# A branch hint on the jump back of TensorE's attention loop, in a language-model tower on one core

## Chip, cores and metric

One NeuronCore of a Trainium2 chip runs the whole kernel. The metric is the device time of one execution in microseconds, the median of several.

## What is computed

Token embedding and 16-head attention, then a bidirectional Mamba block and a low-rank feed-forward block, each on a layer norm and with a residual. The change touches the attention alone:

```python
def _L0_tok_ref(x, emb, wq, bq, wk, bk, wv, bv, wo, bo):
    B, S = x.shape                       # 2, 2048; 16 heads of width 16
    h = emb[x]
    def heads(w, b):
        p = h @ w + b
        return p.reshape(B, S, N_HEADS, D_K).transpose(0, 2, 1, 3)
    Q, K, V = (heads(wq, bq), heads(wk, bk), heads(wv, bv))
    score = jnp.einsum('bhsd,bhtd->bhst', Q, K) / jnp.sqrt(jnp.float32(D_K))
    attn = jax.nn.softmax(score, axis=-1)
    o = jnp.einsum('bhst,bhtd->bhsd', attn, V)
    o = o.transpose(0, 2, 1, 3).reshape(B, S, D_MODEL)
    return o @ wo + bo

h = _L0_tok_ref(...)
h = h + _L0_attn_ref(_layernorm(h), ...)   # Mamba, forward and backward
h = h + _L0_ffn_ref(_layernorm(h), ...)
```

## The kernel before

Four stages follow one another: projections, attention, Mamba, and the output with the feed-forward block. Attention works on 8 groups of 4 heads, each group in 4 chunks of 512 queries. For a chunk TensorE interleaves three kinds of matmul: scores for the row maxima of a later chunk (`a_ps_m`, reduced by VectorE), turned scores (`a_ps_s`, exponentiated by ScalarE) and the products with the values (`a_ps_o`). The engines are ordered by semaphores, and every engine runs its own instruction stream with its own loops. On TensorE and ScalarE, group 0 is written out, a loop of three iterations takes groups 1 to 6 in pairs, and group 7 is written out behind it. On TensorE the chunks of a group are unrolled, so one iteration of the loop holds eight chunks; ScalarE has a loop over chunks within it.

Of the kernel before, what the change touches and what calls it, by code (L numbers as in the profile page):

```python
# [19 lines left out]
G = B * H // HG  # L20
# [212 lines left out]
def attention(nc, sem, q_scr, k_scr, v_all, o_scr):  # L233
# [6 lines left out]
    with ExitStack() as ctx:  # L240
# [70 lines left out]
            body(G - 2, 0, False)  # L311
            body(G - 1, 1, True)

        def groups_first(eng, body):

            body(0, 0, True, False)
            with eng.Fori(0, (G - 2) // 2) as i:
                body(i * 2 + 1, 1, False, False)
                body(i * 2 + 2, 0, False, False)
            body(G - 1, 1, False, True)  # L320

        with nc.Block() as block:
# [99 lines left out]
            def _(pe):  # L422
# [89 lines left out]
                def body(g, buf, first, last):  # L512
# [3 lines left out]
                    for c in range(NC):  # L516
                        chunk(g, buf, c, buf if c else None if first else 1 - buf, following[c + 1], following[c + 2],
                              following[c + 1] is not None)
                groups_first(pe, body)

                pe.wait_ge(exped, ONE + G * NC * ITEMS)
                for t in range(NT - LAG, NT):
# [4 lines left out]
            def _(act):  # L527
# [29 lines left out]
                def body(g, buf, first, last):  # L557
# [3 lines left out]
                    if last:  # L561
                        chunk(g, NC - 1, False, False)
                groups_first(act, body)
                copy_out(G * NC)

# [1135 lines left out]
```

## Time and profile before

| what | value |
|---|---|
| times of three runs | 3516.77, 3485.39, 3500.11 us (median 3500.11) |
| span of the profiled execution | 3515.5 us |
| TensorE matmul busy | 3302.5 us (94%), 25249 instructions |
| VectorE, ScalarE, GpSimd busy | 83%, 78%, 42% |
| all instructions | 72417 |
| instruction queues q8 and q14 | 212 packets, 3.47 MB; 96 packets, 0.78 MB |

The page gives the profiled execution no time beside its span; of the three times, the slowest lies nearest to it. The page's 40 slices are 87.9 us each. Attention fills the slices from about 195 to 1500 us:

```profile
## 2 busy tenths in 40 slices
PE   7699999999999999977999999999999999988798
PEld 4333333333333333335788888888888888876565
DVE  2689999889989999733599999999999999999322
ACT  2168888878878888832799999999899999998344
POOL 3100000000000000000588899898888899899200
PEclk9779999999989999978999999999999999999999
```

Each digit is a share of a slice in tenths: the busy share of an engine, or, in the row PEclk, the clock that TensorE was granted, of full speed.

### The profile page before, as it was taken

The numbers are of one execution on the slowest core, as the hardware profiler recorded it, in microseconds if no ns is written. First come the engines' busy times: TensorE is split into PE (matmuls) and PEld (weight loads), VectorE is DVE, ScalarE is ACT, GpSimd is POOL, SyncE is SP. The second block draws the span as 40 slices with busy tenths as digits, with TensorE's granted clock in tenths as the row PEclk, the third lists the DMA queues.
The fourth block names the chain that finished last, engine by engine and source line by source line (L and its number), as shares of the span: only waits on it lengthen the run. The fifth ranks groups of instructions, "written<-read, shape, count | busy, mean of one in ns | idle before, by whom it ended". The sixth has DMA issues, their size and how long they took to land. (4 is left out here: it accounts for less than half of the span.)

```text
span 3515.5 us, 72417 instructions
## 1 busy us (share of the span) xinstructions
PE 3302.5 (94%) x25249; PEld 2130.5 (61%) x25249; DVE 2910.4 (83%) x2827; ACT 2743.3 (78%) x4665; POOL 1476.2 (42%) x1379
## 2 busy tenths in 40 slices
PE   7699999999999999977999999999999999988798
PEld 4333333333333333335788888888888888876565
DVE  2689999889989999733599999999999999999322
ACT  2168888878878888832799999999899999998344
POOL 3100000000000000000588899898888899899200
PEclk9779999999989999978999999999999999999999
DMA  5430202020211200032111111111111111112431
GB/s 175 111 39 5 41 5 41 7 39 15 32 24 22 36 10 5 5 88 99 37 50 62 66 61 67 64 55 66 53 58 67 61 61 61 57 48 94 136 114 54
DMA packets 94140, 192.57 MB, mean 55 GB/s; under 512 B 16805, under 2 KB 31941, under 8 KB 92297
## 3 DMA queue, kind: packets, MB, share of 16 engines
q1 hardware_dynamic: 82616, 174.28, 18.0%
q10 hardware_dynamic: 9680, 9.84, 0.9%
q0 software_dynamic: 1536, 4.20, 0.6%
q8 instruction: 212, 3.47, 0.4%
q14 instruction: 96, 0.78, 0.1%
HBM read 136.64 MB, written 51.12 MB: 53 GB/s over the span
## 5 line engine op out<-in xcount | busy, mean ns | idle before, releaser
L1215 POOL TENSOR_TENSOR m_g<-m_hs,m_cb 128x512 f32<-128x512 f32 x1024 | 1303.8, 1294 | 194.9 <-PE m_ps_y L1247 87.7
L575 DVE TENSOR_REDUCE a_mx<-a_ps_m 128x2 f32<-128x1024 f32 x1024 | 1242.5, 1224 | 92.9 <-PE a_ps_m L433 73.1
L551 ACT ACTIVATE a_probs<-a_ps_s 128x512 f32<-128x512 f32 x2048 | 1110.6, 596 | 207.4 <-PE a_ps_s L463 156.4
L1347 DVE TENSOR_TENSOR_SCAN m_hs<-m_da,m_carry,m_ps_x 128x512 f32<-128x512 f32 x768 | 938.5, 1262 | 41.4 <-PE m_ps_x L1235 33.1
L433 PE MATMUL a_ps_m<-a_k,a_q 48*128 48x512 f32 x2048 | 773.2, 470 | 34.5 <-DMA a_q<-q_scr 20.0
L463 PE MATMUL a_ps_s<-a_q,a_k 50*128 50x512 f32 x2048 | 773.0, 458 | 12.9 <-issue 5.6
L1307 ACT ACTIVATE m_da<-m_delta,m_a_cur 128x512 f32<-128x512 f32 x1024 | 716.1, 713 | 0.2
L470 PE MATMUL a_ps_o<-a_probs,a_v 128*32 128x256 f32 x8192 | 669.4, 399 | 11.7 <-ACT a_o L538 8.3
L1235 PE MATMUL m_ps_x<-m_ident,m_bu 128*128 128x128 f32 x4096 | 628.5, 276 | 50.0 <-DVE m_hs L1347 35.6
L1292 ACT ACTIVATE m_bu<-m_dut,m_bt 128x512 f32<-128x512 f32 x832 | 593.3, 714 | 67.1 <-PE m_ps_x L1235 67.0
L1247 PE MATMUL m_ps_y<-m_ident,m_g 128*128 128x128 f32 x4096 | 618.0, 274 | 0.6 <-POOL m_g L1215 0.6
L1235 PEld LDWEIGHTS m_ps_x<-m_ident,m_bu 128*128 128x128 f32 x4096 | 481.2, 141 | 190.7 <-issue 90.3
L463 PEld LDWEIGHTS a_ps_s<-a_q,a_k 50*128 50x128 f32 x2048 | 316.6, 189 | 452.2 <-ACT a_probs L551 302.4
L407 POOL TENSOR_TENSOR a_neg_rows<-a_neg_col,a_neg_rows 16x128 fp32r<-16x128 f32 x32 | 14.3, 448 | 1250.1 <-ACT a_neg_rows L532 1250.1
L1247 PEld LDWEIGHTS m_ps_y<-m_ident,m_g 128*128 128x128 f32 x4096 | 482.7, 141 | 1.0 <-POOL m_g L1215 1.0
L470 PEld LDWEIGHTS a_ps_o<-a_probs,a_v 128*32 128x32 f32 x8192 | 164.1, 109 | 387.2 <-issue 220.4
L433 PEld LDWEIGHTS a_ps_m<-a_k,a_q 48*128 48x128 f32 x2048 | 311.0, 193 | 55.7 <-DVE a_mx L575 33.9
L1347 DVE TENSOR_TENSOR_SCAN m_hs<-m_da,m_ps_x 128x512 f32<-128x512 f32 x256 | 300.0, 1205 | 32.8 <-PE m_ps_x L1235 18.7
L841 PE MATMUL m_ps_a<-m_xh,m_taps 128*128 128x256 f32 x768 | 199.1, 380 | 1.2 <-ACT m_xh L881 0.8
L1328 DVE TENSOR_SCALAR m_bu<-m_dut,m_bt 128x512 f32<-128x512 f32 x192 | 188.4, 981 | 0.0
L823 PE MATMUL m_ps_a<-m_xn,m_win 128*128 128x256 f32 x512 | 140.2, 386 | 10.4 <-ACT m_xh L881 5.3
L828 PE MATMUL m_ps_a<-m_win,m_xn 128*128 128x256 f32 x512 | 143.5, 386 | 3.2 <-DVE m_delta L951 2.9
(142 smaller groups left out, 2405.8 us busy)
## 6 DMA issues: line engine op xcount, KB each, us to landing
m_cb<-c_scr SPq DMA_DIRECT2D x128, 512.0 KB, 3.7
y_scr<-m_ysb SPq DMA_DIRECT2D x16, 1024.0 KB, 6.6
ffn_y<-y_scr SPq DMA_DIRECT2D x14, 1024.0 KB, 7.3
a_k<-k_scr SPq DMA_DIRECT2D x96, 128.0 KB, 6.7
a_q<-q_scr SPq DMA_DIRECT2D x96, 128.0 KB, 9.2
q_scr<-p_partsq SPq DMA_DIRECT2D x16, 512.0 KB, 3.3
k_scr<-p_partsk SPq DMA_DIRECT2D x16, 512.0 KB, 3.3
m_xn<-xn_scr SPq DMA_DIRECT2D x16, 512.0 KB, 4.9
```

The costliest lines, as they stand in the source:

```text
L433: nc.tensor.matmul(ps_m[:, i % MR], q_st[row:row + KQ, buf, c, pair, st * P:(st + 1) * P], k_st[row:row + KQ, buf, pair, tc * CH:(tc + 1) ...
L463: nc.tensor.matmul(turned(HG * t + HEADS.index(h)), k_st[row:row + KQM, buf, h // 2, t * P:(t + 1) * P], q_st[row:row + KQM, buf, c, h // ...
L470: last = nc.tensor.matmul(ps_o[h * VW:(h + 1) * VW, cols], v_st[:, buf, t, h], probs[:, t % PR, h, cols], start=t == 0 and half == 0, stop ...
L551: nc.scalar.activation(probs[:, t % PR, HEADS[j]], turned(i), ACT.Exp, scale=float(DK) ** -0.5).then_inc(exped, 1)
L575: nc.vector.reduce_max(mx[:, i:i + wide], ps_m[:, b:b + wide], AX.X).then_inc(m_maxed, 1)
L841: last = nc.tensor.matmul(bank[:, t0:t1], taps[:, z, dt, DC - 1 - back], xh[:, dt, start + t0:start + t1], start=begin, stop=end)
L1215: nc.gpsimd.tensor_tensor(g[:, t % NG], hs[:, t % NHS], cb[:, quarter % 2, n % CQ], ALU.mult).then_inc(g_ok, 1)
L1235: last = nc.tensor.transpose(ps_x[:, t % NX, tb * P:(tb + 1) * P], bu[:, (s * DS + n) % NBU, tb, i * P:(i + 1) * P], ident[:, :])
L1247: last = nc.tensor.matmul(ps_y[:, i, tb * P:(tb + 1) * P], g[:, t % NG, tb * P:(tb + 1) * P], ident[:, :], is_transpose=True, start=n == 0 ...
L1292: nc.scalar.activation(bu[:, m % NBU, tb], dut[:, s % 2, tb], ACT.Copy, scale=bt[:, s % 2, tb, n:n + 1]).then_inc(bt_ok, 1)
L1307: nc.scalar.activation(da[:, t % NDA], delta[:, q, i], ACT.Exp, scale=a_cur[:, z, i, n:n + 1]).then_inc(da_ok, 1)
L1347: nc.vector.tensor_tensor_scan(hs[:, t % NHS, rev], da[:, t % NDA, rev], ps_x[:, t % NX, rev], carry[:, n, i:i + 1] if p else 0.0, ALU.mul ...
```

## The change

`groups_first` builds the loop for TensorE and for ScalarE. It now calls the loop builder with the engine named and passes a flag; TensorE's call sets it. [...] ScalarE's loop has no hint, as before.

```diff
-        def groups_first(eng, body):
+        def groups_first(eng, body, hinted=False):
 
             body(0, 0, True, False)
-            with eng.Fori(0, (G - 2) // 2) as i:
+            with nc.Fori(0, (G - 2) // 2, engines=[eng.engine], hint_back_edge=hinted) as i:
                 body(i * 2 + 1, 1, False, False)
                 body(i * 2 + 2, 0, False, False)
             body(G - 1, 1, False, True)
@@
-                groups_first(pe, body)
+                groups_first(pe, body, hinted=True)
```

## Rows read from the trace of the kernel before

**Rows 1.** Stretches of attention: length, busy us (instructions) by engine, clock, DMA share, GB/s.

```profile
525.00:685.00 160.00, 158.06 (x1516) 58.70 (x1516) 154.04 (x131) 139.50 (x265) 2.83 (x5) 1.00 0.16 25
685.00:740.00 55.00, 52.02 (x393) 18.04 (x389) 39.69 (x34) 36.09 (x68) 1.49 (x2) 0.75 0.47 62
...
1010.00:1070.00 60.00, 56.55 (x459) 19.69 (x457) 46.99 (x41) 42.27 (x80) 1.49 (x2) 0.83 0.43 57
...
1340.00:1500.00 160.00, 157.33 (x1488) 58.74 (x1486) 130.36 (x111) 140.07 (x267) 1.78 (x4) 1.00 0.02 5
```

**Rows 2.** Waits of TensorE, 80 to 1500 us: us in total, times, longest us.

```profile
PE a_ps_m L433 <- DVE a_mx L575: 14.5, 39, 1.1
...
PE a_ps_s L463 <- issue: 5.6, 2, 2.8
```

**Rows 3.** Timeline of TensorE around 690 us: start, us, instruction, idle before.

```profile
688.15 0.64 PE L470 MATMUL a_ps_o<-a_probs,a_v 128*32 128x256 f32 x8
691.54 0.49 PE L463 MATMUL a_ps_s<-a_q,a_k 50*128 50x512 f32 x1 [2.76 <-issue]
```

## The prediction

> TensorE bounds the attention stage, where the change acts: in an undisturbed stretch of 160.00 us it is busy for 158.06 us, VectorE for 154.04 us and ScalarE for 139.50 us [rows 1]. Its loop runs three times over two head groups, so it jumps back twice and leaves once. In the whole stage TensorE has just two long waits of its scores for nothing but issue, 5.6 us together, the longest 2.8 us [rows 2], and one of them lies at 688 us, right where the first jump back falls [rows 3].
>
> [...]
## The result and the profile after

The changed kernel takes 3480.73 us (median of 20 runs, 3469.24 to 3504.11), the kernel before 3498.47 us in the same session (median of 20, 3483.96 to 3526.65). The ratio is 0.9954, with a 95% interval of 0.9938 to 0.9971: faster by 17.7 us of median, less than 1%. Here and below the ratio is estimated from the single runs, without those in a slower state of the chip (two of the kernel before, in the last three experiments), so it can differ from the quotient of the two medians in the fourth digit.

The two profiled executions are 3515.5 and 3478.3 us long and so 37.2 us apart, twice the difference of the medians. The part that the change can touch is told by the loop's own instructions. These are the rows of the loop's line, L317, for TensorE's and ScalarE's sequencers (count, shortest/median/longest ns, first and last start). Before:

```profile
L317 PEldq COMPARE_BRANCH  x3: 79/3339/3412, 687.6 to 1363.9; - x3
L317 ACTq COMPARE_BRANCH  x3: 40/45/45, 688.5 to 1364.8; - x3
L317 PEldq MOVE  x1: 29/29/29, 362.5 to 362.5; - x1
```

After:

```profile
L317 PEldq BRANCH_PREFETCH_HINT  x3: 36/36/50, 355.0 to 1006.2; - x3
L317 PEldq COMPARE_BRANCH  x3: 80/376/382, 679.5 to 1340.9; - x3
L317 ACTq COMPARE_BRANCH  x3: 40/45/45, 680.3 to 1341.7; - x3
L317 PEldq MOVE  x1: 34/34/34, 354.9 to 354.9; - x1
```

TensorE's branch ran three times. The two that jumped took 3.34 and 3.41 us before and 0.38 us after; the one that left took 0.08 us in both. The hint runs at the top of each of TensorE's three iterations, at 355.00, 679.93 and 1006.22 us, and takes 36 to 50 ns; ScalarE's rows have none. Behind the two jumps it is the first instruction of the loop to run. From the loop's entry (MOVE) to its exit (the last COMPARE_BRANCH) it is 1001.4 us before and 986.0 us after, 15.4 us less. The other 21.8 us of the 37.2 lie outside: 7.6 us ahead of the loop, where the kernel before happened to meet a wait of 2.57 us with a clock lapse behind it, and 14.2 us behind it, in code that is the same in both.

The waits of TensorE from 80 to 1500 us after the change, in the columns of [rows 2] (us in total, times, longest):

```profile
PE a_ps_m L433 <- DVE a_mx L575: 14.3, 39, 1.0
...
PE a_ps_s L463 <- ACT a_probs L551: 3.0, 4, 1.4
PE a_ps_o L470 <- issue: 1.3, 1, 1.3
```

The line "a_ps_s <- issue: 5.6, 2, 2.8" of [rows 2] is gone. New are waits of over 1 us for ScalarE and one wait for issue. They stand at the two jumps and shortly behind the exit:

```profile
683.75 0.49 PE L463 MATMUL a_ps_s<-a_q,a_k 50*128 50x512 f32 x1 [1.23 <-ACT a_probs L551]
...
1010.16 0.54 PE L463 MATMUL a_ps_s<-a_q,a_k 50*128 50x512 f32 x1 [1.36 <-ACT a_probs L551]
...
1347.34 0.63 PE L470 MATMUL a_ps_o<-a_probs,a_v 128*32 128x256 f32 x5 [1.29 <-issue]
```

The instruction queue that feeds TensorE, q8, moved one packet less than before (it is TensorE's by the experiments below: with TensorE's groups written out it moves 205 packets, and with ScalarE's written out beside the hint it stays at 211, while q14 falls from 95 to 88):

```profile
q8 instruction: 211, 3.46, 0.4%
```

And the stretches that answer to [rows 1], laid so that each begins as far ahead of the jump as there: length, busy us (instructions) of PE, PEld, DVE, ACT and POOL, then granted clock, DMA share, GB/s.

```profile
676.87:731.87 55.00, 53.12 (x509) 19.68 (x505) 51.35 (x44) 46.58 (x89) 1.49 (x2) 1.00 0.45 63
989.35:1049.35 60.00, 58.50 (x477) 20.70 (x481) 48.29 (x42) 43.63 (x83) 1.49 (x2) 0.83 0.43 57
```

Around the first jump 509 matmuls now run in 55 us, where 393 ran, at full clock. Around the second 477 run in 60 us, where 459 ran: there the clock still lapses, 20.5 us at half of full speed.

### The profile page after: what moved, and what is told of

It is laid out like the page before. It is cut to its first block and busy times, and to the rows that moved or that the text cites. A ratio compares the mean times of both kernels' runs of the same rounds, so it can differ in the third digit from the quotient of the medians.

```text
span 3478.3 us, 72420 instructions
## 1 busy us (share of the span) xinstructions
PE 3282.1 (94%) x25249; PEld 2121.2 (61%) x25249; DVE 2898.0 (83%) x2827; ACT 2743.9 (79%) x4665; POOL 1476.6 (42%) x1379
## 5 line engine op out<-in xcount | busy, mean ns | idle before, releaser
L433 PE MATMUL a_ps_m<-a_k,a_q 48*128 48x512 f32 x2048 | 765.3, 466 | 34.7 <-DMA a_q<-q_scr 20.3
L470 PE MATMUL a_ps_o<-a_probs,a_v 128*32 128x256 f32 x8192 | 661.1, 394 | 10.3 <-ACT a_o L538 8.6
L1347 DVE TENSOR_TENSOR_SCAN m_hs<-m_da,m_ps_x 128x512 f32<-128x512 f32 x256 | 300.3, 1206 | 32.8 <-PE m_ps_x L1235 20.5
L1328 DVE TENSOR_SCALAR m_bu<-m_dut,m_bt 128x512 f32<-128x512 f32 x192 | 176.1, 917 | 0.0
```

The source lines that it names most:

```text
L433: nc.tensor.matmul(ps_m[:, i % MR], q_st[row:row + KQ, buf, c, pair, st * P:(st + 1) * P], k_st[row:row + KQ, buf, pair, tc * CH:(tc + 1) ...
L470: last = nc.tensor.matmul(ps_o[h * VW:(h + 1) * VW, cols], v_st[:, buf, t, h], probs[:, t % PR, h, cols], start=t == 0 and half == 0, stop ...
L1347: nc.vector.tensor_tensor_scan(hs[:, t % NHS, rev], da[:, t % NDA, rev], ps_x[:, t % NX, rev], carry[:, n, i:i + 1] if p else 0.0, ALU.mul ...
```

## Experiments

"Lapse" is a stretch of the granted clock at 0.5 inside attention. Every ratio is to the kernel before, run beside it on the same chip. The first four shared one median of before, 3497.4 us (35 runs), the last three another, 3496.15 us (29 runs). Each experiment has 12 runs.

### A plain instruction in the hint's place

```diff
             with eng.Fori(0, (G - 2) // 2) as i:
+                if marked:                      # TensorE only
+                    eng.nop(nofuse=True)
                 body(i * 2 + 1, 1, False, False)
```

> One plain no-operation instruction at the top of TensorE's loop, where the changed kernel has the hint; no hint. It shifts the code behind it by as much as the hint does. If the hint itself shortens the jump (theory A), this kernel is the kernel before: jumps of about 3.3 us, waits of TensorE of about 2.8 us behind both, lapses of the granted clock at them, and a ratio to the kernel before of 1.000 within 0.002. If the gain came from where the following code stands (theory B), the ratio is the changed kernel's, about 0.995.

Measured: 3499.89 us, ratio 1.0009 (0.9983 to 1.0036).

```profile
L317 PEldq COMPARE_BRANCH  x3: 79/3400/3716, 679.8 to 1349.1; - x3
```

```profile
PE a_ps_s L465 <- issue: 6.1, 2, 3.2
```

The first line is the branch, the second are TensorE's waits between 190 and 1505 us. Both jumps are at least as long as before (3.40 and 3.72 us), with lapses of 23.9 and 6.8 us at them. One more instruction at the loop's head gives nothing; what gains is the hint.

### TensorE's groups written out

```diff
+            if unrolled:                        # TensorE only; no hint
+                for g in range(G):
+                    body(g, g % 2, g == 0, g == G - 1)
+                return
```

> TensorE's eight groups are written out, so there is no loop in attention, no jump and no hint. Theory A: no wait for issue near the third and the fifth group, no lapse of the clock there, and the time is the best that any treatment of the jumps can give: the hinted kernel's three remaining waits (1.23, 1.36 and 1.29 us) and the clock lapse behind one of them go too, so 3498 - 22 to 28, 3470 to 3476 us, ratio 0.992 to 0.994. If the time lost at the jumps has another cause, such as the loads of the next group's queries that fall there, waits and lapses stay at those places and the ratio is 1.000.

Measured: 3484.12 us, ratio 0.9960 (0.9938 to 0.9982). Without any jump on TensorE the kernel is as fast as the hinted one, not faster, and the ratio misses the 0.992 to 0.994 expected. The profiled execution, the slowest of its 12 runs, still has waits where the groups 3 and 5 begin, and they are of the size of those in the hinted kernel:

```profile
699.34 0.46 PE L470 MATMUL a_ps_s<-a_q,a_k 50*128 50x512 f32 x1 [1.30 <-ACT a_probs L558]
...
1040.04 0.46 PE L470 MATMUL a_ps_s<-a_q,a_k 50*128 50x512 f32 x1 [1.32 <-ACT a_probs L558]
```

Lapses of 34.1 and 13.7 us follow them, where none was expected. Here TensorE has no jump at all, so these waits cannot come from one of its own. ScalarE's sequencer shows where they come from: its branch starts at 695.77 us, its next instruction at 698.39 us, and at the other place 1036.43 and 1039.08 us. ScalarE still has the loop, and no hint. In the hinted kernel its jump leaves the same mark: branch at 680.34, next instruction at 682.89 us, and in the timeline of ScalarE

```profile
678.65 2.32 ACT L551 ACTIVATE a_probs<-a_ps_s 128x512 f32<-128x512 f32 x4 [0.16 <-PE a_ps_s L463]
683.10 3.27 ACT L551 ACTIVATE a_probs<-a_ps_s 128x512 f32<-128x512 f32 x6 [2.13 <-PE a_ps_s L463]
```

The releaser named there, TensorE's scores, did not hold it: TensorE had ended its last ones at 682.52 us and was itself waiting for ScalarE, while ScalarE's sequencer went on only at 682.89 us. The 2.13 us are ScalarE's own jump. In the kernel before it lay hidden behind TensorE's longer one: ScalarE's branch is at 688.46 us there, the next instruction of both sequencers at 691.01 us, and the scores come at 691.54 us [rows 3].

### Pauses in the written-out kernel

Each 64 waits are built as 32 instructions (71616 in all, against 71552 without the two pauses), so the code behind the pauses moves as well.

```diff
                 for g in range(G):
+                    if pause and g in (3, 5):
+                        for _ in range(64):
+                            eng.wait_ge(ident32_ok, ONE + 1)   # long since reached
                     body(g, g % 2, g == 0, g == G - 1)
```

> The written-out kernel again, with 64 waits on a semaphore that is long since reached put ahead of the groups 3 and 5, where the loop of the kernel before jumps back; they hold TensorE's sequencer for about 3 us each and fetch nothing by a jump. If it is the idle time that costs the clock (theory A), lapses of 20 to 27 us at half clock come back behind the pauses and the time is that of the kernel before, ratio about 1.000, at most 0.998. If the lapse belongs to the jump or to its fetch, only the two pauses are lost, some 6 us, and the ratio is 0.994 to 0.996.

Measured: 3501.87 us, ratio 1.0012 (0.9983 to 1.0042), all of the gain gone.

```profile
688.76 0.47 PE L470 MATMUL a_ps_s<-a_q,a_k 50*128 50x512 f32 x1 [2.54 <-issue]
...
728.02 1.08 PE L477 MATMUL a_ps_o<-a_probs,a_v 128*32 128x256 f32 x8 [2.52 <-issue]
...
1037.04 0.47 PE L470 MATMUL a_ps_s<-a_q,a_k 50*128 50x512 f32 x1 [2.47 <-issue]
```

The pauses stand at 688.76 and 1037.04 us; the wait at 728.02 us is a block of instructions that came late by itself: its packet starts at 725.04 us and takes 1.65 us. Lapses of 20.5, 23.9 and 3.4 us go with them in this order, so a lapse comes with an idle time that has no jump in it. Against the written-out kernel without pauses the median is 17.7 us higher. That is not the price of 5 us of pause: TensorE already waited 1.30 and 1.32 us at these two places, so its idle time there grew by 2.4 us in all. Nor is it shown that the pauses alone cost it, since the moved code may have brought the wait at 728.02 us; the same move without pauses wasn't run. The two single traces don't show the difference either: the lapses in attention come to 68.3 us without pauses (the slowest of its 12 runs) and to 58.0 us with them.

### The hinted kernel, its code moved by 80 instructions

```diff
+                for _ in range(160):            # built as 80 instructions
+                    pe.wait_ge(ident32_ok, ONE + 1)
                 pe.wait_ge(ident32_ok, ONE + 1)
                 pe.wait_ge(consts, ONE + 2)
```

> The changed kernel with 80 instructions more (160 waits that cost nothing, built as 80) at the head of TensorE's attention stage, where TensorE waits for the first loads anyway. They move the loop's first instruction from shortly ahead of the end of a 16 KB block of instructions to shortly behind the start of one. If the waits that the hinted kernel keeps (1.23 and 1.36 us, each 33 recorded instructions behind the jump, and 1.29 us, 47 behind the exit) come from the block after the hinted one being fetched only after the jump, all three vanish, no clock lapse follows the jumps, and the ratio is that of the written-out kernel, 0.992 to 0.994. If the remaining wait belongs to the hinted jump itself, it stays, and the ratio is about 0.995.

Measured: 3485.40 us, ratio 0.9961 (0.9938 to 0.9984), and both readings of the expectation miss. The kernel has 72500 instructions in all, 80 more than the changed one. The waits did not vanish but grew:

```profile
L317 PEldq COMPARE_BRANCH  x3: 88/3344/3349, 685.7 to 1361.0; - x3
```

```profile
PE a_ps_s L463 <- issue: 5.8, 2, 2.9
```

The branches take 3.34 us, as in the kernel before without a hint. Only the exit's wait is gone. The profiled execution is again the slowest of its 12 runs, with two lapses of 23.9 us, and its loop takes 999.7 us, about as long as the 1001.4 us of the kernel before. So this trace doesn't show where the other runs gain their 12 us of median. It looks as if the hint had done nothing, so the same move was run without it.

### The same move without the hint

Its edit is that of the last experiment, made on the kernel before.

> The kernel before, without the hint, with the same 80 instructions at the head of TensorE's attention stage that the shifted hinted kernel had. That kernel took 0.9961 of the time of the kernel before, though its trace showed the jumps as long as without a hint. If the instructions' new places gain time by themselves, this kernel's ratio is 0.995 to 0.997 as well. If they gain nothing, it is 0.999 to 1.001, and the hint must have worked in most of the untraced runs of the shifted kernel. The two jumps show their full wait of TensorE, 2.7 to 3.2 us, either way.

Measured: 3506.38 us, ratio 1.0038 (1.0009 to 1.0067), slower than before and than either reading expected.

```profile
L317 PEldq COMPARE_BRANCH  x3: 83/4867/5003, 686.8 to 1372.3; - x3
```

```profile
PE a_ps_s L463 <- issue: 8.8, 2, 4.5
```

At this place an unhinted jump costs 4.87 and 5.00 us, and TensorE's waits are 4.3 and 4.5 us where 2.7 to 3.2 us were expected. So the new places gain nothing by themselves. The hint worked here too: it took 1.5 to 1.7 us off each jump, and its gain in time is 1.0038 against 0.9961. In the two traces the loop takes 1011.4 and 999.7 us, 11.7 us apart; the rest of the gain, some 15 us by the ratios, is not seen in them. The trace's 16 KB instruction packets show the difference. In the kernel before, the last packet ahead of the jump starts 5.8 us ahead of it, at 681.85 us, and the one for the target at 688.54 us. With the move and no hint two packets follow the jump (686.82 us) at once, at 687.45 and 687.86 us, and the second takes 2.46 us. With the move and the hint there is one in their place, at 686.34 us, 0.6 us after the branch began.

### ScalarE's groups written out beside TensorE's hint

```diff
-                groups_first(act, body)
+                groups_first(act, body, unrolled=True)
```

> The changed kernel, hint on TensorE and all, with ScalarE's eight groups written out, so that ScalarE no longer jumps back at the groups 3 and 5. Theory A2: the waits of 1.23 and 1.36 us that TensorE keeps behind the hinted jumps are ScalarE's own unhinted jump (2.5 to 2.6 us between its branch and its next instruction) passed on. Then both fall under 0.3 us, only the wait behind the loop's exit (1.29 us) stays, lapses of the clock at the jumps are gone, and the ratio is 0.991 to 0.994. Rival: they are TensorE's own fetch of the block behind the hinted one; then they stay at 1.2 to 1.4 us, and the ratio at 0.995.

Measured: 3476.24 us, ratio 0.9944 (0.9918 to 0.9970). The ratio lies just above the 0.991 to 0.994 expected, with an interval that reaches into it. TensorE's waits between 190 and 1505 us, and the stretches of its two jumps (TensorE's branch at 685.65 and 1010.64 us), laid as before:

```profile
PE a_ps_o L474 <- issue: 2.8, 2, 1.7
...
PE a_ps_s L467 <- ACT a_probs L555: 0.4, 2, 0.2
```

```profile
683.03:738.03 55.00, 54.28 (x525) 20.34 (x521) 53.01 (x45) 48.17 (x91) 1.50 (x2) 1.00 0.46 63
994.21:1054.21 60.00, 59.50 (x568) 22.10 (x568) 57.60 (x50) 52.25 (x100) 1.95 (x3) 1.00 0.40 57
```

The waits at the jumps are gone (within 10 us behind each jump TensorE's only longer wait is one of 0.3 us for ScalarE's copy of the output), both stretches run at full clock, and 568 matmuls fit into 60 us, where 459 ran in the kernel before. The wait behind the exit stays (1.02 us). The loop takes 975.0 us, against 986.0 with the hint alone and 1001.4 before: 325 us from branch to branch each time, against 338.8 and 337.5 us behind the two jumps before.

### Both written out

> No hint; the groups are written out on TensorE and on ScalarE, so neither has a long jump in attention. With TensorE alone written out the ratio was 0.9960, with waits of 1.30 and 1.32 us of TensorE for ScalarE and lapses behind both. Theory A2: those two waits and their lapses go, about 2.6 us and 5 to 15 us, ratio 0.991 to 0.994; what remains are waits where a block of instructions comes late by itself. Rival (the two waits have another cause): they stay, ratio 0.996.

Measured: 3484.78 us, ratio 0.9970 (0.9942 to 0.9997). The time misses the range expected. The edit is the written-out loop of both engines, made on the kernel before, without a hint. The two waits and their lapses are gone as theory A2 says, but this kernel's trace has waits for late blocks of instructions:

```profile
212.57 0.62 PE L474 MATMUL a_ps_o<-a_probs,a_v 128*32 128x256 f32 x4 [2.56 <-issue]
...
389.49 0.63 PE L474 MATMUL a_ps_o<-a_probs,a_v 128*32 128x256 f32 x1 [2.12 <-issue]
```

The last packets ahead of them start at 209.08 and 385.52 us and take 1.75 and 1.96 us, against about 0.9 to 1.3 us for most. The wait at 389 us, with a lapse of 10.2 us, stands also in the kernel with TensorE alone written out (at 393.64 us, 2.11 us, with a lapse of 20.5 us), but not in the one with pauses, and in none with the loop. So the written-out kernel is not the bare kernel without jumps that it was meant to be: it brings a wait of its own. That this wait is why it misses the range was not tried.

## Why the prediction was right, and where its sum was not

The forecast was 3485 us with 3464 to 3506 as its range, and faster by under 1%; the kernel measures 3480.7 us against 3498.5 us. The direction, the size and the mechanism hold. Two terms of its sum were off: the waits won were too large, and the clock won was more likely too small. That the sum came so near the median is in part luck, since these errors cancel.

**Main cause.** With the hint the target of TensorE's two jumps, the loop's first instruction, is there ahead of the jump. In the kernel before, a packet of instructions starts 0.9 us after the first branch (688.54 against 687.62 us), and the next instruction of TensorE's sequencer comes only at 691.01 us. In the hinted kernel the last packet ahead of the branch at 679.49 us starts at 673.80 us and the next at 680.53 us, and between them, at 679.93 us, the loop's first instruction runs already; at the second jump it runs at 1006.22 us, between packets at 1000.09 and 1006.90 us. The branch instruction falls from 3.34 and 3.41 us to 0.38 us. That leaves TensorE, the engine that bounds attention [rows 1], idle for shorter times, and part of the clock lapses that follow such idle times do not happen: in the two traces the loop had 47.8 us at half the full clock before and 20.5 us after. A plain instruction in the hint's place changed nothing (3499.9 us against 3497.4, ratio 1.0009), so the hint itself does it and not the shift of the code behind it. Besides its three executions of the hint the changed kernel runs the same number of instructions, 72420 against 72417.

**The place of the loss: right.** The prediction took two waits of together 5.6 us for the two jumps back, and counted the lower clock behind them as part of their price, 25 us in all. With the jumps' waits removed on TensorE (by the hint) and on ScalarE (by writing its groups out) the loop took 975.0 us in place of 1001.4 us, 26.4 us less: 13.8 us for the first jump, whose wait was 2.76 us, and 12.5 us for the second, whose wait was 2.82 us.

**The waits: 5.6 us to win was too much.** The prediction let both waits vanish. What remained was 1.23 us behind the first jump, 1.36 us behind the second, and 1.29 us new behind the exit, 3.9 us; so 1.7 us were won. The two causes are different:

- At the jumps TensorE now waits for ScalarE. ScalarE jumps back in its own loop 0.8 us later and has no hint: between its branch and its next instruction lie 2.5 to 2.7 us. Before, the two jumps ended together (next instruction of both at 691.01 us), and TensorE's own hid it. With ScalarE's groups written out beside the hint, both waits were gone and the kernel took 3476.2 us, ratio 0.9944 (0.9918 to 0.9970). With TensorE written out and ScalarE's loop left, they were there again, 1.30 and 1.32 us. The interval of 0.9944 overlaps that of the hint alone, so that this second step is a gain in time is seen in the trace and not settled by the times.
- Behind the exit a block of instructions is missing. The prediction named this as possible, with a clock loss; there was a wait of 1.29 us and no lapse. The packets of instructions can be read so: the last one ahead of the exit's branch (1335.25 against 1340.90 us) brings the loop's head, as at the two jumps, the jump isn't taken, and 4 us later, at 1344.84 us, a further packet is fetched that TensorE waits for. What a packet holds the trace doesn't show. In the whole run TensorE's queue moved 211 packets in place of 212: one less for each jump, one more for the exit.

**The clock: 10 us was more likely too little, and its reason fell.** The prediction inferred from three times, some 15 us apart, that a typical run carries one lapse and not two. The traces say otherwise. In the four kernels whose jumps took 3.3 us or more (before, with a plain instruction in the hint's place, and with the code moved, with and without the hint) each of the eight jumps had its lapse, of 6.8 to 34.1 us, and one of these runs took 3490.2 us, below the median of its kernel. Nor does a difference of 15 us between two runs point to a lapse at a jump: of the 37.2 us between the two traces 21.8 lie outside the loop. 17.7 us of median less 1.7 us of waits leaves some 16 us for the clock, but the interval of the gain, 10 to 22 us, doesn't rule 10 us out. In the two traces the loop's lapses went from 27.3 + 20.5 us to 20.5 us, and the loop became 15.4 us shorter: 3.0 us by the waits inside it and 12.4 us by the clock. A lapse costs a little under half its length here: 13.8 us less the wait of 2.76 is 11.0 us for the 27.3, 12.5 us less 2.82 is 9.7 for the 20.5.

That the idle time brings the lapse, and not the jump, is borne out by waits without a jump of TensorE: with its groups written out, waits of 1.30 to 2.11 us had lapses of 13.7 to 34.1 us, and of two pauses of 2.5 us put into that kernel each had one, of 20.5 and 3.4 us. The pauses brought its median from 3484.1 to 3501.9 us. They made the idle time at these places only 2.4 us longer in all, but they also moved the code, so how much of the 17.7 us is theirs isn't shown.

**The way to the slower side: didn't come.** The prediction feared that the fetched block might displace the one needed next all through the loop. TensorE's queue moved 211 packets against 212, with one more behind the exit and none more in the loop.

**A theory that fell.** The waits left at the jumps were first read as TensorE's own: the target's block ends shortly behind the loop's head (in the kernel before, the next packet starts at 691.67 us, 3.1 us after the one of 688.54 us), and the next one comes too late. Moving the code by 80 instructions should have removed them. What settled it was ScalarE's part, above. The move removed the wait behind the exit, but the jumps then took 3.34 us with the hint and 4.87 and 5.00 us without it (ratios 0.9961 and 1.0038, with intervals that don't overlap). So in these traces what a jump costs, and what a hint saves, differs with the place of the code, 3.0 us a jump saved in one place and 1.5 to 1.7 us in the other. With the hint the packets differ too: at the first jump, the last one before the loop's first instruction runs starts 5.7 us ahead of the branch in the first place (673.80 against 679.49 us), and 0.6 us after the branch's start in the other (686.34 against 685.72 us). Why the place decides that isn't shown. With the code moved and the hint, the kernel is also 12 us faster by median than the kernel before, though in its trace the jumps and the whole loop are about as long (999.7 us against 1001.4); the trace is of its slowest run, and what its other runs did is not known.

What stays open beside this: how often a wait of a given length brings a lapse, why the second pause was followed by only 3.4 us of it, and what a hint on ScalarE's loop would give, which wasn't tried.

## What to carry to other kernels

Where two engines run loops in step and both jump back at the same point, as here, look at both jumps: TensorE's, of 3.34 us, hid ScalarE's, of 2.55 us, and once it was down to 0.38 us ScalarE's was waited for. Shorten one and look who is waited for next, and treat both. Cost a wait of TensorE by what the clock does behind it and not by its own length: here two waits of together 5.6 us cost 26.4 us. And compare medians of many runs or the part that changed, since two single traces of these kernels differed by 21.8 us in code that is the same.

## What the runs showed of the hardware that was not expected

Waits of TensorE from 190 us to attention's last matmul in the nine traces, and the lapses that begin within or right behind them:

| wait | number | with a lapse | lapse |
|---|---|---|---|
| 1.7 to 4.5 us | 17 | 16 | 3.4 to 34.1 us |
| 0.8 to 1.4 us | 11 | 3 | 13.7 to 34.1 us |

The length of the lapse doesn't follow that of the wait: 34.1 us came behind one of 1.30 us, 6.8 us behind one of 2.90 us. No lapse began in this stretch without a wait ahead of it. Waits of 1.30, 1.32 and 1.36 us between dense matmuls had a lapse behind them, those of 1.23 and 1.29 us had none, and neither had one of 2.56 us; so no limit can be read from these rows.

The spread of the changed kernel's runs goes for the most part with this clock. Over its 20 runs the mean granted clock goes from 0.965 (3504.11 us) to 0.975 (3471.92 us), and its correlation with the time is -0.89.
